# Two Mamba layers and a 16-head attention: C products in two rings, four dA buffers, a reordered attention queue

## The chip, the cores and the metric

The kernel runs on one core of one Trainium2 chip. The metric is the device time of one execution in microseconds. Engines in this text: TensorE (PE in the profile; PEld is its weight load), VectorE (DVE), ScalarE (ACT), Pool (POOL, also GpSimd) and the SP queue, which issues all DMA transfers.

## The reference

Two layers over x of 8 batches x 1024 tokens x 256 features, all float32. Each layer is `x + gate * sublayer(LN(x) * (1 + scale) + shift)`, first with a mixer and then with a feed-forward net whose operands are rounded to FP4 in blocks of 16. In layer 0 the mixer is attention with 16 heads of width 16 and relative positions within 128 (hence tables of 384 columns for each tile of 128 tokens). In layer 1 it is two stacked Mamba layers. The part that the change touches most is this recurrence, over time t for 512 channels and 16 states:

```
dt = softplus(dt @ dt_w + dt_b);   A = -exp(A_log)
dA = exp(dt_t[:, :, None] * A)
h  = dA * h + (dt_t * u_t)[:, :, None] * B_t[:, None, :]
y  = einsum('bdn,bn->bd', h, C_t)
y  = (y + u * Dskip) * silu(z)
```

## The kernel before

`network` runs the stages one after another: modulation, attention (`attention_loop` in it), feed-forward, modulation, `mamba_layer` twice (x2 to x_mid, x_mid to x3), feed-forward. Every engine has its own instruction stream, ordered by hand; semaphores (`wait_ge(sem, value)`) join them.

**Attention loop.** 128 heads (16 x 8 batches), 8 tiles of 128 query rows each. In the round of tile i TensorE computes `scores` of tile i + 1, two position tables of the next head (`table`, L883), the transposes of the probabilities of tile i (`turn`, L899) and the context of tile i - 1 (L918). ScalarE keeps the tables in `tab` (L966) and takes the exponentials (L971). The SP queue stores each table to DRAM (L784) and loads it back skewed by one column a row (`load_skew`, L793), in four parts of two tiles with four DMAs each; `scores` of the next head needs them (L866 stands before them). For each head SP also loads `opnd` (q, kl, kr, L771), a second copy of the first 96 rows of q and kl, `eopnd` (L775), which `table` reads, and `val` (L778). `opnd` of head n + 1 and `eopnd` of head n + 2 are issued at the start of head n.

**Mamba layer.** An item is half a batch (512 tokens); a layer has 16. Of each item, 64 slots s = 16 c + n are run, one for each chunk c of 128 channels and state n. In slot s:

- ScalarE makes dA (exp, L2198) into `dA[:, s % 2]`, in PSUM,
- Pool makes bx = dtu * B (L1921) into one of `RINGS` = 4 SBUF buffers,
- VectorE scans over 512 steps (`tensor_tensor_scan`, L2016) with inputs dA and bx, and writes the state to `hs` (PSUM) or, in the 18 slots of `TIMES_C_POOL`, to `hs_sb` (SBUF),
- one slot later VectorE multiplies the state of slot s - 1 by C (L1976), or three slots later Pool does, in its 18 slots (L1928), both into the ring `g` of 4,
- TensorE adds g to `y_ps` with the identity as weights (L2159), in the order of the slots; VectorE multiplies the sum by silu(z) (`combine`, L1983).

The rest of an item is put into fixed slots by the constants `AT_...`: input projection, convolution, z, x_dbl, dt projections and the softplus of the next item or chunk, output projection and LN of the item before, LN of the item after next (first layer). Softplus of a chunk is six ScalarE instructions in a row (`log_steps`, L2177 to L2184) with buffers v, e, p1, q1 and lnp, one sum on VectorE (L2002) and three products or differences on Pool (L1934, L1937, L1940: e, dt, dtu). The LN of the output is scaled and shifted on VectorE by L2040 and L2044 (in the second layer L2049 and L2053 follow), the LN of the input by L2065 and L2068; Pool adds the residual (L1952). PSUM is full: two banks each for dA, hs, y_ps and ring. `run` unrolls the first and last items and has a loop of two items a round between them, on every engine.

## Time and profile before

| what | us |
|---|---|
| median of 3 runs (10250.23 to 10259.6) | 10254.26 |
| the profiled execution | 10262.97 |
| its span, first to last instruction | 10261.3 |
| busy: TensorE / VectorE / ScalarE / Pool | 8391.0 / 8398.0 / 5633.4 / 4948.9 |
| mean granted TensorE clock | 0.923 |

The span is the time from the first to the last instruction of one execution. An engine is busy while it runs a compute instruction; the time in which such an instruction is held up after its start counts as busy too. Idle time is put down to what ended it. The clock is a share of 2.4 GHz.

### The profile page before, as it was taken

Reading aid. Unit: us, or ns where it says so; the run is one execution under the profiler, and the core shown is the slowest. Engines: PE = TensorE matmul, PEld = TensorE weight load, DVE = VectorE, ACT = ScalarE, POOL = GpSimd, SP = SyncE. Lnnn points to the kernel's source line nnn. Section 1 sums busy time; section 2 is a strip of 40 time slices with the busy share of each in tenths; the row PEclk is TensorE's granted clock in tenths of the full one; section 3 lists DMA queues with packets and bytes.
Section 4 is the critical chain, followed back from the end, with each engine's and each line's share of the span. In section 5 each row is a group of like instructions: output and inputs, shape, how many; then the busy total and the mean of one; then the engine's idle time right before and its main releaser. Section 6 shows DMA issues by size and latency. Waiting matters only on the chain. (4 is left out here: it accounts for less than half of the span.)

```text
span 10261.3 us, 177062 instructions
## 1 busy us (share of the span) xinstructions
PE 8391.0 (82%) x48396; PEld 4841.9 (47%) x48396; DVE 8398.0 (82%) x13204; ACT 5633.4 (55%) x9153; POOL 4948.9 (48%) x4685
## 2 busy tenths in 40 slices
PE   4569899989988888499688888888688888887599
PEld 2236666666666666366333333333233333333366
DVE  4558888888888887699588888888688888888799
ACT  1237777777777776133365555555455555555233
POOL 0000000000000000088488888888598888888487
PEclk7779999999999999699898998898899999999799
DMA  5578888888888888311111111111122221122111
GB/s 178 204 234 281 277 278 279 279 279 278 277 279 277 277 278 261 111 43 42 61 74 76 76 68 55 68 74 75 51 80 84 84 84 71 62 81 80 45 43 40
DMA packets 1218155, 1498.79 MB, mean 146 GB/s; under 512 B 101997, under 2 KB 1073277, under 8 KB 1185000
## 3 DMA queue, kind: packets, MB, share of 16 engines
q1 hardware_dynamic: 1217832, 1495.78, 44.7%
q14 instruction: 279, 2.29, 0.1%
q8 instruction: 44, 0.72, 0.0%
HBM read 932.33 MB, written 564.60 MB: 146 GB/s over the span
## 5 line engine op out<-in xcount | busy, mean ns | idle before, releaser
L2159 PE MATMUL mb_y_ps<-mb_g,ident 128*128 128x512 f32 x4096 | 2227.9, 654 | 589.9 <-DVE mb_g L1976 356.3
L1921 POOL TENSOR_TENSOR mb_bx<-mb_dtu,mb_bc 128x512 f32<-128x512 f32 x2048 | 2569.3, 1282 | 132.7 <-DVE mb_hs L2016 78.6
L2198 ACT ACTIVATE mb_dA<-mb_dt,mb_a_neg 128x512 f32<-128x512 f32 x2048 | 1403.7, 689 | 1854.9 <-DVE mb_hs L2016 1181.4
L1355 POOL MEMSET f_magic<- 128x1 f32 x2 | 0.2, 98 | 3842.8 <-POOLq L127 3842.8
L2159 PEld LDWEIGHTS mb_y_ps<-mb_g,ident 128*128 128x128 f32 x4096 | 789.3, 204 | 1782.9 <-issue 755.4
L966 ACT ACTIVATE at_tab<-at_e_ps 128x384 f32<-128x384 f32 x2064 | 1011.8, 490 | 968.4 <-PE at_e_ps L883 967.4
L1020 DVE TENSOR_REDUCE at_nmax<-at_s_ps 128x1 f32<-128x1024 f32 x1025 | 1255.2, 1225 | 35.2
L899 PE MATMUL at_pT_ps<-ident,at_probs 128*128 128x128 f32 x8192 | 1115.7, 280 | 140.3 <-ACT at_probs L971 131.8
L971 ACT ACTIVATE at_probs<-at_s_ps,at_nmax 128x1024 f32<-128x1024 f32 x1025 | 1140.6, 1113 | 96.2 <-DVE at_nmax L1020 77.0
L899 PEld LDWEIGHTS at_pT_ps<-ident,at_probs 128*128 128x128 f32 x8192 | 920.0, 142 | 403.3 <-ACT at_probs L971 378.1
L2016 DVE TENSOR_TENSOR_SCAN mb_hs<-mb_dA,mb_carry,mb_bx 128x512 f32<-128x512 f32 x736 | 927.7, 1280 | 204.8 <-POOL mb_bx L1921 117.2
L1976 DVE TENSOR_TENSOR mb_g<-mb_hs,mb_bc 128x512 f32<-128x512 f32 x1472 | 994.0, 675 | 69.9 <-PE mb_y_ps L2159 68.6
L2016 DVE TENSOR_TENSOR_SCAN mb_hs<-mb_dA,mb_bx 128x512 f32<-128x512 f32 x736 | 893.6, 1223 | 165.0 <-ACT mb_dA L2198 96.1
L866 PE MATMUL at_s_ps<-at_opnd 105*128 105x512 bf16 (+3 forms) x2818 | 808.8, 327 | 201.9 <-DMA at_skew<-at_tables 199.2
L1018 DVE TENSOR_TENSOR at_s_ps<-at_s_ps,at_skew 128x384 f32<-128x384 f32 (+1 forms) x1025 | 541.2, 528 | 495.6 <-PE at_s_ps L870 375.1
L1928 POOL TENSOR_TENSOR mb_g<-mb_hs_sb,mb_bc 128x512 f32<-128x512 f32 x576 | 736.5, 1279 | 312.6 <-DVE mb_hs_sb L2016 180.2
L1025 DVE COPY at_probsT<-at_pT_ps 128x512 f32<-128x512 f32 x1024 | 697.0, 681 | 0.0
L918 PE MATMUL at_c_ps<-at_probsT,at_val 128*32 128x128 f32 x16384 | 663.9, 280 | 1.6 <-ACT at_probsT L978 1.6
L870 PE MATMUL at_s_ps<-ident,at_skew 128*128 128x128 f32 x2818 | 612.9, 275 | 0.0
L2092 PE MATMUL mb_ring<-mb_xc,mb_diag 128*128 128x512 f32 x1024 | 526.8, 600 | 41.6 <-ACT mb_u L2249 39.0
L918 PEld LDWEIGHTS at_c_ps<-at_probsT,at_val 128*32 128x32 f32 x16384 | 387.4, 109 | 214.6 <-issue 203.9
L866 PEld LDWEIGHTS at_s_ps<-at_opnd 105*128 105x128 bf16 x2818 | 242.8, 98 | 435.2 <-DMA at_skew<-at_tables 223.9
(236 smaller groups left out, 14473.1 us busy)
## 6 DMA issues: line engine op xcount, KB each, us to landing
at_tables<-at_tab SPq DMA_DIRECT2D x2064, 192.0 KB, 3.5
at_skew<-at_tables SPq DMA_DIRECT2D x1030, 256.0 KB, 3.1
mb_bc<-mb_bc_rows SPq DMA_DIRECT2D x256, 1024.0 KB, 6.4
at_skew<-at_tables SPq DMA_DIRECT2D x773, 128.0 KB, 3.5
at_opnd<-at_q_st SPq DMA_DIRECT2D x129, 210.0 KB, 3.4
at_opnd<-at_kl_st SPq DMA_DIRECT2D x129, 210.0 KB, 3.9
at_opnd<-at_kr_st SPq DMA_DIRECT2D x129, 210.0 KB, 5.2
at_eopnd<-at_q_st SPq DMA_DIRECT2D x130, 192.0 KB, 4.3
```

The costliest lines, as they stand in the source:

```text
L866: mm = nc.tensor.matmul(s_ps[:, b, a * P:z * P], opnd[:, u, 0, q], opnd[:, u, side, a * P:z * P], start=True, stop=(len(near) == 0))
L899: mm = nc.tensor.transpose(pT_ps[:, hb, k * P:(k + 1) * P], probs[:, i % 2, c:c + P], ident[:, :])
L918: mm = nc.tensor.matmul(c_ps[lane * VW:(lane + 1) * VW, q:q + P], val[:, h.u, k + lane, :], probsT[:, i0 % 2, (k + lane) * P:(k + lane + 1 ...
L966: nc.scalar.activation(tab[:, e, :], e_ps[:, 0:BAND], ACT.Copy).then_inc(s_tab, 1)
L971: nc.scalar.activation(probs[:, i % 2, :], s_ps[:, i % 2, :], ACT.Exp, bias=nmax[:, i % 2:i % 2 + 1], scale=1.0).then_inc(s_exp, 1)
L1020: nc.vector.tensor_reduce(nmax[:, b:b + 1], s_ps[:, b, :], axis=AX.X, op=ALU.max, negate=True).then_inc(s_max, 1)
L1921: pool.tensor_tensor(bx[:, s % RINGS, :], dtu[:, c, :], bc[:, 0, n, :], ALU.mult).then_inc(s_bx, 1)
L1928: pool.tensor_tensor(g[:, s1 % RINGS, :], state(s1), bc[:, 1, s1 % STATE, :], ALU.mult).then_inc(s_gp, 1)
L1976: nc.vector.tensor_tensor(g[:, s1 % RINGS, :], state(s1), bc[:, 1, n, :], ALU.mult).then_inc(s_g, 1)
L2016: nc.vector.tensor_tensor_scan(state(s), dA[:, s % DA_RING, :], bx[:, s % RINGS, :], initial=carry[:, s:s + 1] if k.u else 0.0, op0=ALU.mu ...
L2159: nc.tensor.matmul(y_ps[:, c % 2, :], ident[:, :], g[:, s1 % RINGS, :], start=False, stop=(n == STATE - 1)).then_inc(s_y, 1)
L2198: nc.scalar.activation(dA[:, s % DA_RING, :], dt[:, c, :], ACT.Exp, scale=a_neg[:, c, n:n + 1]).then_inc(s_dA, 1)
```

## The change

**Attention queue.** `eopnd` is gone: `table` reads rows 0 to 95 of `opnd`, whose three loads have a semaphore each and are issued one head earlier than they were, at tile 6 of head n for head n + 2. Both tables of a tile are stored by one DMA. `load_skew` of a part stands before the table store of the next tile, and `val` moves from tile 0 to tile 2.

**Mamba.** Four dA buffers: slots with s % 4 of 0 and 1 use PSUM, 2 and 3 use `dA_sb` in SBUF. VectorE's products have a ring of 3 (`g_dve`), Pool's one of 2 (`g_pool`); TensorE adds VectorE's one slot later as before, and Pool's five slots later (`SUM_LAG_POOL`), so the order of the sum changes; waits on `s_y` are counted with `summed`. Softplus works in dt[:, c] and dtu[:, c] in place of v and e, lnp becomes p1; ScalarE's six instructions are split over two slots and Pool's three over three. Centring (four instructions) is split into two slots of two. The load of the C rows waits apart from that of the B rows. Slots are moved. The core of the diff:

```diff
-            def store_table(n1, u1, e):
-                ge(sp, s_tab, n1 * NE + e + 1)
-                part = e // 2 // (TT // len(PARTS))
-                sp.dma_start(table_dram[u1, e % 2, e // 2, 0:P, SPAN:SPAN + BAND], tab[:, e, :]).then_inc(s_tw[part], 16)
+            def store_tables(n1, u1, t):
+                ge(sp, s_tab, n1 * NE + 2 * t + 2)
+                part = [t < z for _, z in PARTS].index(True)
+                sp.dma_start(table_dram[u1, :, t, 0:P, SPAN:SPAN + BAND].rearrange("s p u -> p s u"),
+                             tab[:, 2 * t:2 * t + 2, :]).then_inc(s_tw[part], 16)
...
-                load_opnd(n + 1, 1 - u)
-                ge(sp, s_E, (n + 1) * NE)
-                load_eopnd(n + 2, u)
                 for i in range(TT):
-                    for e in range(2 * i, 2 * i + 2):
-                        store_table(n + 1, 1 - u, e)
                     for part, (_, z) in enumerate(PARTS):
-                        if z - 1 + LAG - 1 == i + 1:
+                        if z + 1 == i:
                             load_skew(n + 1, 1 - u, part)
-                        if z - 1 + LAG - 1 == i + 1 + TT:
+                        if z + 1 == i + TT:
                             load_skew(n, u, part)
-                    if i == 0:
+                    if i == TT - 2:
+                        ge(sp, s_S, n * TT + TT)
+                        load_opnd(n + 2, u)
+                    store_tables(n + 1, 1 - u, i)
+                    if i == 2:
                         ge(sp, s_pv, n * TT)
                         load_val(n + 1, 1 - u)
...
-                if e == 0:
-                    ge(pe, s_eop[u1], h.j * 32 + 32)
+                if e < 2:
+                    ge(pe, s_op[e][u1], h.j * 16 + 16)
                 ge(pe, s_tab, n1 * NE + e)
                 side, t = e % 2, e // 2
                 ext = (key_ext, query_ext)[side]
-                mm = nc.tensor.matmul(e_ps[:, 0:BAND], eopnd[:, u1, side, t * P:(t + 1) * P],
+                mm = nc.tensor.matmul(e_ps[:, 0:BAND], opnd[0:ROWS, u1, side, t * P:(t + 1) * P],
...
-AT_DTK, AT_DTK_ACT = (52, 2, 15, 32), (58, 8, 21, 38)
-AT_DTK_DVE, AT_DTK_POOL = (59, 9, 22, 39), (63, 13, 26, 43)
+AT_DTK, AT_DTK_ACT = (52, 2, 15, 32), (56, 8, 21, 38)
+AT_DTK_DVE, AT_DTK_POOL = (58, 11, 23, 40), (59, 12, 24, 41)
...
-AT_Y = (29, 38, 54, 4)
-AT_ONORM = 26
-AT_RES = 44
-AT_OCENTER, AT_OSCALE = 34, 37
-AT_HCENTER, AT_HSCALE = 56, 59
-AT_XIN = 48
-AT_LN = 50
+AT_Y = (29, 38, 54, 7)
+AT_ONORM, AT_OCENTER, AT_OSCALE = 26, (33, 34), 44
+AT_RES, AT_RES_LAST = 47, 50
+AT_XIN = 50
+AT_LN, AT_HCENTER, AT_HSCALE = 53, (58, 59), 61
...
-DA_RING = 2
+DA_RING, DA_PSUM = 4, 2
+G_DVE, G_POOL = 3, 2
...
+def sum_order(s):
+
+    return (s + (SUM_LAG_POOL if s in TIMES_C_POOL else 1), s in TIMES_C_POOL)
...
+def last_summed(c):
+
+    return max(range(c * STATE, (c + 1) * STATE), key=sum_order)
...
+        def decay(s):
+            i = s % DA_RING
+            return dA[:, i, :] if i < DA_PSUM else dA_sb[:, i - DA_PSUM, :]
...
+        def summed(t, s):
+            return t.n * SLOTS + sums_to(s, t.n_static == 0, t.n_static == items - 1)
+
+        def product_read(eng, t, slots, i, ring):
+
+            i = turned_over(i, ring, len(slots))
+            if i >= 0 or t.n_static != 0:
+                t = t if i >= 0 else t.plus(-1)
+                ge(eng, s_y, summed(t, slots[i]))
...
-                            sp.wait_ge(s_y, k.n * SLOTS + (IC - 1) * STATE + n + 4)
                         for i in range(2):
+                            if i == 1 and not first_body(k):
+                                at = (IC - 1) * STATE + n
+                                sp.wait_ge(s_y, summed(k, max(range(at, at + 4), key=sum_order)))
...
+                            p = slots_before(s1, True)
+                            pool.wait_ge(s_scan, t.n * SLOTS + s1 + 1)
+                            product_read(pool, t, by_pool, p, G_POOL)
+                            pool.tensor_tensor(g_pool[:, p % G_POOL, :], state(s1), bc[:, 1, s1 % STATE, :],
...
+                    def rest(t, c):
                         pool.wait_ge(s_ln, t.n * IC + c + 1)
-                        pool.tensor_tensor(e[:, :], q1[:, :], e[:, :], ALU.subtract).then_inc(s_rest, 1)
+                        pool.tensor_tensor(dtu[:, c, :], q1[:, :], dtu[:, c, :], ALU.subtract).then_inc(s_rest, 1)
+
+                    def make_dt(t, c):
                         pool.wait_ge(s_rest, t.n * IC + c + 1)
                         pool.wait_ge(s_vchain, t.n * IC + c + 1)
-                        pool.tensor_tensor(dt[:, c, :], v[:, :], e[:, :], ALU.subtract).then_inc(s_dt, 1)
-                        ge(pool, s_bx, (t.n - 1) * SLOTS + (c + 1) * STATE)
+                        pool.tensor_tensor(dt[:, c, :], dt[:, c, :], dtu[:, c, :], ALU.subtract).then_inc(s_dt, 1)
+
+                    def make_dtu(t, c):
                         pool.wait_ge(s_dt, t.n * IC + c + 1)
                         pool.tensor_tensor(dtu[:, c, :], dt[:, c, :], u[:, t.u, c, :], ALU.mult).then_inc(s_dtu, 1)
-                    if scan and s in AT_DTK_POOL[1:]:
-                        make_dtu(k, AT_DTK_POOL.index(s))
+                    for i, step in enumerate((rest, make_dt, make_dtu)):
+                        if scan and s - i in AT_DTK_POOL[1:]:
+                            step(k, AT_DTK_POOL.index(s - i))
+                        if head and s - i == AT_DTK_POOL[0]:
+                            step(k.plus(1), 0)
...
-                    nc.vector.tensor_tensor(g[:, s1 % RINGS, :], state(s1), bc[:, 1, n, :], ALU.mult).then_inc(s_g, 1)
+                    d = slots_before(s1, False)
+                    product_read(dve, t, by_dve, d, G_DVE)
+                    nc.vector.tensor_tensor(g_dve[:, d % G_DVE, :], state(s1), bc[:, 1, n, :], ALU.mult).then_inc(s_g, 1)
...
-                dve.wait_ge(s_y, t.n * SLOTS + (c + 1) * STATE)
+                dve.wait_ge(s_y, summed(t, last_summed(c)))
...
-                nc.vector.scalar_tensor_tensor(v[:, :], v[:, :], 0.0, lnp[:, :], ALU.max, ALU.add).then_inc(s_vchain, 1)
+                nc.vector.scalar_tensor_tensor(dt[:, c, :], dt[:, c, :], 0.0, p1[:, :], ALU.max, ALU.add).then_inc(s_vchain, 1)
...
-                        nc.vector.tensor_tensor_scan(state(s), dA[:, s % DA_RING, :], bx[:, s % RINGS, :],
+                        nc.vector.tensor_tensor_scan(state(s), decay(s), bx[:, s % RINGS, :],
...
+                        if s1 not in TIMES_C_POOL:
+                            d = slots_before(s1, False)
+                            pe.wait_ge(s_g, t.n * TC_DVE + d + 1)
+                            nc.tensor.matmul(y_ps[:, c % 2, :], ident[:, :], g_dve[:, d % G_DVE, :],
+                                             start=False, stop=(s1 == last_summed(c))).then_inc(s_y, 1)
+                    if s >= SUM_LAG_POOL and scan or s < SUM_LAG_POOL and tail:
+                        lag = s - SUM_LAG_POOL
+                        t, s1 = (k, lag) if lag >= 0 else (b, SLOTS + lag)
                         if s1 in TIMES_C_POOL:
-                            pe.wait_ge(s_gp, t.n * TC_POOL + slots_before(s1 + 1, True))
-                        else:
-                            pe.wait_ge(s_g, t.n * TC_DVE + slots_before(s1 + 1, False))
-                        nc.tensor.matmul(y_ps[:, c % 2, :], ident[:, :], g[:, s1 % RINGS, :],
-                                         start=False, stop=(n == STATE - 1)).then_inc(s_y, 1)
+                            c, p = s1 // STATE, slots_before(s1, True)
+                            pe.wait_ge(s_gp, t.n * TC_POOL + p + 1)
+                            nc.tensor.matmul(y_ps[:, c % 2, :], ident[:, :], g_pool[:, p % G_POOL, :],
+                                             start=False, stop=(s1 == last_summed(c))).then_inc(s_y, 1)
...
+                    ge(act, s_dA, (t.n - 1) * SLOTS + (c + 1) * STATE)
+                    ge(act, s_bx, (t.n - 1) * SLOTS + (c + 1) * STATE)
...
+                    nc.scalar.activation(dt[:, c, :], src_ps, ACT.Identity, bias=cols[:, 1, c:c + 1])
+                    nc.scalar.activation(dtu[:, c, :], src_ps, ACT.Abs, bias=cols[:, 1, c:c + 1]).then_inc(s_dpc, 1)
                     act.wait_ge(s_dpc, m + 1)
-                    step = Steps(act, s_achain, m * 2)
-                    step(nc.scalar.activation(e[:, :], e[:, :], ACT.Exp, scale=-1.0))
-                    step(nc.scalar.activation(p1[:, :], e[:, :], ACT.Identity, bias=one[:, :]))
+                    nc.scalar.activation(dtu[:, c, :], dtu[:, c, :], ACT.Exp, scale=-1.0).then_inc(s_achain, 1)
+
+                def log_steps(t, c):
+
+                    m = t.n * IC + c
+                    act.wait_ge(s_achain, m * 2 + 1)
+                    ge(act, s_vchain, m)
+                    ge(act, s_rest, m)
+                    nc.scalar.activation(p1[:, :], dtu[:, c, :], ACT.Identity, bias=one[:, :]).then_inc(s_achain, 1)
+                    act.wait_ge(s_achain, m * 2 + 2)
                     nc.scalar.activation(q1[:, :], p1[:, :], ACT.Identity, bias=minus_one[:, :])
-                    nc.scalar.activation(lnp[:, :], p1[:, :], ACT.Ln).then_inc(s_ln, 1)
...
-                        nc.scalar.activation(dA[:, s % DA_RING, :], dt[:, c, :], ACT.Exp,
+                        nc.scalar.activation(decay(s), dt[:, c, :], ACT.Exp,
                                              scale=a_neg[:, c, n:n + 1]).then_inc(s_dA, 1)
 
                     if scan and s in AT_DTK_ACT[1:]:
-                        log_steps(k, AT_DTK_ACT.index(s), 0)
+                        exp_steps(k, AT_DTK_ACT.index(s), 0)
+                    if scan and s - 1 in AT_DTK_ACT[1:]:
+                        log_steps(k, AT_DTK_ACT.index(s - 1))
```

## Rows read from the trace of the kernel before

**Rows 1.** Windows of attention and both Mamba layers; columns in its first line.
```profile
core 0: us, PE busy (x) PEld busy (x) DVE busy (x) ACT busy (x) POOL busy (x), PEclk, DMA share, GB/s
...
2000.00:2500.00 500.00, 451.92 (x5036) 331.96 (x5034) 407.69 (x602) 355.45 (x565) 0.00 (x0) 0.99 0.89 279
...
5550.60:7083.20 1532.60, 1278.72 (x2816) 543.10 (x2816) 1361.72 (x1904) 898.45 (x1407) 1352.91 (x1134) 0.91 0.18 70
7757.60:9278.40 1520.80, 1253.07 (x2818) 534.18 (x2816) 1343.52 (x1767) 867.11 (x1356) 1352.73 (x1090) 0.93 0.21 78
```

**Rows 2.** Instructions of two tiles: ns min/median/max, first and last start.
```profile
L784 SPq DMA_DIRECT2D at_tables<-at_tab x2064: 319/373/1252, 637.1 to 4071.5; - x188
...
L1976 DVE TENSOR_TENSOR mb_g<-mb_hs,mb_bc x1472: 655/675/694, 5050.3 to 9536.8; 128x512 f32<-128x512 f32 x184
```

**Rows 3.** Waits of the whole run: total us, times, longest.
```profile
PE at_s_ps L866 <- DMA at_skew<-at_tables: 199.2, 145, 6.3
...
DVE mb_hs L2016 <- POOL mb_bx L1921: 181.4, 146, 6.3
...
DVE mb_hs L2016 <- ACT mb_dA L2198: 178.8, 110, 2.6
...
PE at_pT_ps L899 <- ACT at_probs L971: 131.8, 421, 0.6
...
DVE mb_g L1976 <- PE mb_y_ps L2159: 68.6, 85, 2.7
```

**Rows 4.** Timeline of the SP queue and of TensorE in one head: start, us.
```profile
2019.62 0.36 SPq L771 DMA_DIRECT2D at_opnd<-at_q_st  x1
...
2023.17 2.44 SPq L793 DMA_DIRECT2D at_skew<-at_tables  x4
...
2029.88 0.45 PE L866 MATMUL at_s_ps<-at_opnd 105*128 105x512 bf16 x2 [1.64 <-DMA at_skew<-at_tables]
```

**Rows 5.** Instructions of the output store of the first layer's loop, one an item.
```profile
L1868 SPq MOVE x_mid<-mb_o_sb x12: 29/29/29, 5550.6 to 7083.2; - x12
```

**Rows 6.** Groups, 5550.6 to 7083.2: busy us, mean ns | idle before.
```profile
L1921 POOL TENSOR_TENSOR mb_bx<-mb_dtu,mb_bc 128x512 f32<-128x512 f32 x705 | 884.4, 1281 | 47.8 <-DVE mb_hs L2016 23.3 <-issue 22.6 <-POOL mb_dtu L1940 1.5
...
L1976 DVE TENSOR_TENSOR mb_g<-mb_hs,mb_bc 128x512 f32<-128x512 f32 x506 | 341.9, 676 | 25.4 <-PE mb_y_ps L2159 24.6
L2016 DVE TENSOR_TENSOR_SCAN mb_hs<-mb_dA,mb_bx 128x512 f32<-128x512 f32 x263 | 319.7, 1223 | 59.5 <-ACT mb_dA L2198 36.4 <-POOL mb_bx L1921 22.1
L2016 DVE TENSOR_TENSOR_SCAN mb_hs<-mb_dA,mb_carry,mb_bx 128x512 f32<-128x512 f32 x243 | 306.9, 1281 | 76.6 <-POOL mb_bx L1921 44.9 <-ACT mb_dA L2198 30.8
...
L1937 POOL TENSOR_TENSOR mb_dt<-mb_v,mb_e 128x512 f32<-128x512 f32 x44 | 65.4, 1485 | 3.4
...
L2002 DVE SCALAR_TENSOR_TENSOR mb_v<-mb_v,mb_lnp 128x512 f32<-128x512 f32 x44 | 43.4, 987 | 0.0
```

**Rows 7.** Timeline of VectorE and Pool around L2040, first layer.
```profile
5667.77 4.84 DVE L2040 TENSOR_TENSOR mb_o_sb<-mb_o_sb,mb_ln 128x1024 f32<-128x1024 f32 x1
5667.80 3.73 POOL L1921 TENSOR_TENSOR mb_bx<-mb_dtu,mb_bc 128x512 f32<-128x512 f32 x3
```

**Rows 8.** Timeline of VectorE and Pool around L2049 and L2053, second layer.
```profile
7566.03 2.28 DVE L2049 TENSOR_TENSOR mb_o_sb<-mb_o_sb,mb_xin 128x1024 f32<-128x1024 f32 x1
...
7567.19 2.24 POOL L1934 TENSOR_TENSOR mb_e<-mb_q,mb_e 128x512 f32<-128x512 f32 x1
...
7569.43 1.20 DVE L2053 TENSOR_TENSOR mb_o_sb<-mb_o_sb,mb_mod 128x1024 f32<-128x1024 f32 x1
7569.51 2.23 POOL L1937 TENSOR_TENSOR mb_dt<-mb_v,mb_e 128x512 f32<-128x512 f32 x1
```

**Rows 9.** DMA issues of the page: KB each, median us to landing.
```profile
at_eopnd<-at_q_st SPq DMA_DIRECT2D x130, 192.0 KB, 4.3
```

**Rows 10.** Windows of 3 us, columns as in rows 1: TensorE's clock falls.
```profile
5718.00:5721.00 3.00, 1.12 (x2) 0.30 (x2) 3.00 (x4) 0.32 (x1) 1.19 (x1) 1.00 1.02 418
...
5724.00:5727.00 3.00, 1.49 (x2) 0.00 (x0) 3.00 (x4) 0.52 (x1) 2.78 (x3) 0.50 0.73 287
```

More of the change, by code:

```diff
@@ L743, in attention_loop @@
         c_ps = pb("c_ps", [P, BANK])
-        s_op = [sem(f"opnd_loaded{u}") for u in range(2)]
-        s_eop = [sem(f"eopnd_loaded{u}") for u in range(2)]
+        s_op = [[sem(f"{n}_loaded{u}") for u in range(2)] for n in ("q", "kl", "kr")]
         s_val = [sem(f"val_loaded{u}") for u in range(2)]
@@ L837, in _ @@
                 ge(sp, s_ctx[u], 16 * (heads // 2))
-            ge(sp, s_op[0], 48 * (heads // 2 + 1))
+            for k in range(3):
+                for u in range(2):
+                    ge(sp, s_op[k][u], 16 * (heads // 2 + 1))
             ge(sp, s_val[0], 16 * (heads // 2 + 1))
-            for u in range(2):
-                ge(sp, s_eop[u], 32 * (heads // 2 + 1))
+            for part, (a, z) in enumerate(PARTS):
+                ge(sp, s_tw[part], 16 * (z - a) * (heads + 1))
             for part in range(len(PARTS)):
@@ L1619, with sums_to, turned_over @@
 TC_DVE, TC_POOL = slots_before(IC * STATE, False), slots_before(IC * STATE, True)
+def sum_order(s):
+    return (s + (SUM_LAG_POOL if s in TIMES_C_POOL else 1), s in TIMES_C_POOL)
+def sums_to(s, first=False, last=False):
+    at, pool = sum_order(s)
+    n = 0
+    for i in range(IC * STATE):
+        i_at, i_pool = sum_order(i)
+        n += (i_at, i_pool) <= (at, pool)
+        if not first:
+            n -= (i_at - IC * STATE, i_pool) > (at, pool)
+        if not last:
+            n += (i_at + IC * STATE, i_pool) <= (at, pool)
+    return n
+def last_summed(c):
+    return max(range(c * STATE, (c + 1) * STATE), key=sum_order)
+def turned_over(i, ring, count):
+    return i - ring if i >= ring else max(range(i % ring, count, ring)) - count
 EXP_LN = "natural_log_exp_and_others"
@@ L1819, in state @@
             return hs[:, slots_before(s1, False) % 2, :]
+        def decay(s):
+            i = s % DA_RING
+            return dA[:, i, :] if i < DA_PSUM else dA_sb[:, i - DA_PSUM, :]
+        by_dve = [s for s in range(SLOTS) if s not in TIMES_C_POOL]
+        by_pool = [s for s in range(SLOTS) if s in TIMES_C_POOL]
+        def summed(t, s):
[5 more added lines that the diff above has]
+                ge(eng, s_y, summed(t, slots[i]))
         def run(eng, body):
@@ L1946, in body @@
                         norm_scale(t, 1, s_ors)
-                    if tail and s == AT_RES:
+                    if tail and s == (AT_RES_LAST if last else AT_RES):
                         t = k.plus(-1)
@@ L1957, in body @@
                         norm_scale(t, 0, s_hrs)
-                    if head and s == AT_DTK_POOL[0]:
-                        make_dtu(k.plus(1), 0)
             run(pool, body)
@@ L2261, in body @@
                     if head and s == AT_DTK_ACT[0]:
-                        log_steps(a, 0, 1)
-                    if tail and s == AT_OCENTER:
+                        exp_steps(a, 0, 1)
+                    if head and s == AT_DTK_ACT[0] + 1:
+                        log_steps(a, 0)
+                    if tail and s in AT_OCENTER:
+                        half = AT_OCENTER.index(s)
                         act.wait_ge(s_ors, b.n + 1)
-                        center(o_sb, 1).then_inc(s_ocen, 1)
-                    if ahead and first and s == AT_HCENTER:
-                        t = k.plus(2)
+                        center(o_sb, 1, half).then_inc(s_ocen, 1)
+                    if ahead and first and s in AT_HCENTER:
+                        t, half = k.plus(2), AT_HCENTER.index(s)
                         act.wait_ge(s_hrs, t.n + 1)
-                        center(src, 0).then_inc(s_hcen, 1)
+                        center(src, 0, half).then_inc(s_hcen, 1)
             run(act, body)
```

58 lines of the change are left out of this document (22 added, 36 removed).

## The prediction

> **What bounds the kernel now.** I read the time by stage first: busy times in windows [rows 1], and the first and last start of one instruction of each stage [rows 2], by which the attention loop runs from 637 to 4071 us and the two Mamba layers from 5,050 to 9,537. In attention TensorE is busy 451.9 of 500 us at clock 0.99, and DMA holds a share of 0.89; in Mamba VectorE and Pool are both busy for close to nine tenths, and TensorE for 83% at clock 0.91. So each stage has its own limit.
>
> Attention: TensorE's idle time is nearly all two waits [rows 3], 199.2 us for the shifted tables' loads (skew) and 131.8 us for the exponentials. Over 128 heads the first is 1.55 us a head. The timeline [rows 4] shows the place: right before the four skew loads of 2023.17 the queue issues five operand loads (the first at 2019.62), and TensorE stands 1.64 us until 2029.88.
>
> Mamba: the x_mid store's register move is executed 12 times from 5550.6 to 7083.2 [rows 5], so 11 items (two per batch) take 1532.6 us, 139.3 each; in the second layer the same stretch is 1520.8 [rows 1], / 11 = 138.3. Mean 138.8, 32 items in all. Per item VectorE is busy 1361.7 / 11 = 123.8 and Pool 1352.9 / 11 = 123.0 [rows 1]. Neither is full, so I asked what stands between them. VectorE's waits over the whole run [rows 3] are 181.4 us for bx, 178.8 for dA and 68.6 for y_ps. The groups [rows 6] and two timelines [rows 7, 8] show something that the waits view doesn't: VectorE operations whose two inputs both lie in SBUF never run beside a Pool operation. The LN product L2040 (1024 elements) starts at 5667.77, takes 4.84 us, and ends 1.1 us after Pool's run of three bx (5667.80 + 3.73); the same size takes 1.20 us at L2053, which got in first, and then Pool's dt product took 2.23 us where Pool's product of that size averages 1.28 (L1921). L2049 and Pool's rest product (2.28 and 2.24) show both sides again. The softplus sum L2002, also two SBUF inputs, averages 987 ns where half of 1.20 would be 600. The scans (dA in PSUM, bx in SBUF) and the C products (state in PSUM) run with Pool busy nine tenths of the time, and their means are 1223, 1281 and 676 ns: nothing stretches them.
>
> So the real sum of a Mamba item is of time that excludes other time. Pool's own work is about 121 us (123.0 less some 2 in which it was stood off: (1485 - 1281) ns x 4 at L1937, the rest spread). VectorE's operations with two SBUF inputs are 4 sums of 0.6 and 4 row operations of 1.20: 7.2 us. Together 128.2 of 138.8; the other 10.6 us neither of the two runs.
>
> **The change, part by part.**
>
> *Four dA buffers, two of them in SBUF.* This decides. `decay(s)` gives PSUM for s % 4 in 0, 1 and `dA_sb` for 2, 3. So 32 of an item's 64 scans now read dA and bx both from SBUF. No row shows such a scan. Nearest are the two-SBUF operations of the same engine [rows 6 to 8], which excluded Pool whole, and on the other side the scans with one SBUF input, which excluded nothing. What the change moves is where an input lies, and by that the first rows are the nearer ones; the scan's own kind, nearer to the second, tells only how long it takes. I take the first: each scan holds Pool off for its 1.25 us (mean of 1223 and 1281), or waits for Pool. 32 x 1.25 = 40.0 us, and the sum is 128.2 + 40.0 = 168.2 us. Bounds: nothing (the scan doesn't exclude), and 40.0 plus poorer overlap.
>
> How much idle time of both is left? Of today's 10.6, dA waits are 178.8 / 32 = 5.6, and four buffers remove them; I keep 4.3 for the starts of items and of loop rounds. 168.2 + 4.3 = 172.5 us, 33.7 more than now; x 32 = +1,078 us. Check on VectorE alone: about 117 us of work not held up plus waits; 172.5 leaves it 55 us to wait, 1.7 us for each two-SBUF scan, between the 0.6 of a half-run Pool product and the 3.7 that L2040 waited. Low end: no idle time at all and scans of 1.20 us, 166.6, +890. High end: all of today's idle kept and 4 us more where Pool has filled its four bx and VectorE runs alone, 183, +1,414.
>
> The Trainium skill, page "SBUF — State Buffer", section "Who interferes with whom", states that a VectorE instruction with two SBUF inputs contends with a Pool instruction that reads SBUF, the later one blocking until the other ends, and doesn't contend with at most one SBUF input. The trace agrees for the tensor products and sums. By that rule the scans cost the 40.0 us above; by a reading of only the waits view, where the dA wait is 5.6 us an item, the same edit would gain up to 179 us.
>
> *C products in rings of their own, Pool's summed five slots late.* Same number of products and matmuls. TensorE no longer stands at Pool's product before it sums VectorE's; VectorE's 68.6 us for y_ps go. They lie inside the idle time above, which I have already cut; with Pool and the scans as the limit I price it at nothing more. If that cover is gone (first rival) it is worth up to 2.1 us an item. The B and C loads wait apart on the SP queue; B of rows 4 on stands behind the C wait of the rows before, which comes up to five slots later. The first use of rows 4 to 7 is slot 4 of the next item, and Pool is then slower than now. Nothing.
>
> *Softplus in dt's and dtu's buffers, split over two slots on ScalarE and three on Pool; centring in halves; slots spread.* The same instructions, none added: six on ScalarE, one on VectorE, three on Pool for each channel. The sum on VectorE still has two SBUF inputs. ScalarE's burst of six, which now delays a dA, is broken up; that is the dA wait again, counted once. L2040 moves from slot 37 to 44. Its 3.6 us of standing are Pool's working time, so moving it doesn't change the sum. Nothing.
>
> *Attention queue.* Two operand loads a head go, 192 KB each (a median of 4.3 us to land for one) [rows 9], 16 table stores become 8 of twice the size, and the three operand loads leave the place before the skew loads for a place one head earlier, at tile 6. Bytes: 393 KB less at 279 GB/s [rows 1] is 1.4 us a head; the stall is 1.55. The two agree, and are one gain, not two. After it the exponentials are next: where TensorE stalls now, ScalarE catches up, and a wait of some 0.3 us comes back. I take 1.2 us x 128 = 150 us. Bounds: 199 (the stall goes, nothing comes) and 40 (the table stores of 384 KB land later and the skew loads are still late). New waits: the first table of a head needs its q operand, issued about two tiles (6 us) before, against 4 us to land. Hidden, by 1 to 2 us.
>
> **Sum.** The profiled execution took 10,262.97 us, 9 above the median of 10,254. +1,078 - 150 = +928; on the median 11,182, rounded 11,180. Own range of this case: +890 - 200 to +1,414 - 40, so 10,940 to 11,630.
>
> **The rivals.**
>
> *Scans with two SBUF inputs run beside Pool.* This one ends on the other side. For it: no row shows such a scan excluding Pool, and a scan takes nearly twice a product's time for as many elements (1223 against 676 ns), so that both reads might fit one port. Against: the tensor operations above. Then the dA waits (5.6) and y_ps waits (2.1) go, at most 7.7 an item, with Pool's 128.2 plus loop starts as the floor; I take 5.5 x 32 = 176, with attention 326: about 9,930. It decides where the scans cost less than some 10 us an item (150 / 32 + 5.5), a quarter of the 40. Chance 0.16.
>
> *TensorE's clock falls and it becomes the limit.* Clock 0.50, the lower level of 1.2 GHz, came in the window from 5724 after TensorE had been busy 1.12 of 3 us from 5718 on [rows 10]. With items a quarter longer its share of busy time falls from 83% to below 70%. Its 116 us at 0.91 (1278.7 / 11) are 151 at a mean clock of 0.70 (hidden), 192 at 0.55 (20 more than 172.5, x 32 = +620: 11,800). Chance 0.06.
>
> *The parts cancel.* Exclusion is partial, near the 10 us of the first rival: within 20 us of 10,254. Chance 0.03.
>
> **How the numbers follow.** My case 0.75, clock 0.06: slower 0.81. Faster 0.16. Within 0.2% (20 us, about what a measurement tells) 0.03. The range holds my case and most of the clock's: 10,850 to 11,900; the faster rival is left out.
>
> **What would show it.** Right: Scans on `dA_sb` average well over 1.25 us, or bx and the Pool products well over 1.28; items take about 172 us; dA waits of VectorE fall to nearly nothing; TensorE's wait for skew falls from 199 to under 60 us, and heads take some 1.2 us less than the (4071 - 637) / 128 = 26.8 of now. Wrong: durations of bx and of scans as now. Then the item is at or under 138 us and the first rival holds. If durations are longer but the item is under 160, Pool's idle time took the exclusion.

## The result, and the profile after

The kernel got slower: 10,600.5 us (median, 10,595.2 to 10,602.1) against 10,252.2 for the kernel before beside it; ratio 1.0338, interval 1.032 to 1.0356. That is +348 us where +928 was predicted. The sign and the mechanism hold, the sizes of four terms don't. Two windows of the kernel after (columns as in [rows 1]), the middle of attention and 11 Mamba items of the first layer, and the stores that mark the items and the attention:

```profile
2000.00:2500.00 500.00, 482.72 (x5386) 348.61 (x5385) 436.56 (x644) 377.38 (x603) 0.00 (x0) 1.00 0.88 280
5402.70:7119.10 1716.40, 1345.78 (x2817) 534.86 (x2816) 1606.39 (x1907) 901.77 (x1407) 1701.57 (x1134) 0.89 0.17 62
```

```profile
L1910 SPq MOVE x_mid<-mb_o_sb x12: 29/29/29, 5402.7 to 7119.1; - x12
L1910 SPq MOVE x<-mb_o_sb x12: 29/29/38, 7879.0 to 9581.4; - x12
L778 SPq DMA_DIRECT2D at_tables<-at_tab x1032: 359/390/815, 638.9 to 3854.1; - x172
```

The item goes from 138.8 to 155.4 us (1716.4 / 11 = 156.0 and 1702.4 / 11 = 154.8), x 32 = +531 us. Attention's table stores now end at 3854 and not at 4071 [rows 2]: 217 us less. (531 - 217 = 314; the other 34 of the 348 us are not located in a stage.) Pool is busy 1701.57 of 1716.40 us, 99%: it is the bound, and nothing hides what it loses. The groups by form in those 11 items tell what it loses, and when (busy, mean ns | idle before):

```profile
L1965 POOL TENSOR_TENSOR mb_bx<-mb_dtu,mb_bc 128x512 f32<-128x512 f32 x705 | 1126.5, 1620 | 0.0
L1972 POOL TENSOR_TENSOR mb_g_pool<-mb_hs_sb,mb_bc 128x512 f32<-128x512 f32 x198 | 327.3, 1653 | 0.0
L2064 DVE TENSOR_TENSOR_SCAN mb_hs<-mb_dA_sb,mb_bx 128x512 f32<-128x512 f32 x125 | 255.5, 2050 | 16.5 <-POOL mb_bx L1965 15.4
L2064 DVE TENSOR_TENSOR_SCAN mb_hs<-mb_dA,mb_bx 128x512 f32<-128x512 f32 x140 | 169.7, 1222 | 24.2 <-POOL mb_bx L1965 23.6
```

The same scan takes 2050 ns with its decays in SBUF and 1222 with them in PSUM, as before [rows 6]; Pool's product grew from 1281 ns to 1620. One exclusion in the timeline of the kernel after (start, duration):

```profile
5429.20 1.71 POOL L1977 TENSOR_TENSOR mb_dtu<-mb_q,mb_dtu 128x512 f32<-128x512 f32 x1
...
5429.72 2.29 DVE L2064 TENSOR_TENSOR_SCAN mb_hs<-mb_dA_sb,mb_carry,mb_bx 128x512 f32<-128x512 f32 x1
5430.88 2.18 POOL L1965 TENSOR_TENSOR mb_bx<-mb_dtu,mb_bc 128x512 f32<-128x512 f32 x1
```

The scan first stands behind Pool's operation of before (it starts at 5429.72, the other ends at 5429.20 + 1.71 = 5430.91), then runs while the next Pool product stands: 2.18 us where an unhindered one takes 1.27, so 0.9 lost and not the scan's 1.25.

### The profile page after: what moved, and what is told of

The parts are those of the page before. It is cut to its first block and busy times, and to the rows that moved or that the text cites. A ratio compares the mean times of both kernels' runs of the same rounds, so it can differ in the third digit from the quotient of the medians.

```text
span 10593.4 us, 174238 instructions
## 1 busy us (share of the span) xinstructions
PE 8635.9 (82%) x48396; PEld 4793.6 (45%) x48396; DVE 9096.6 (86%) x13204; ACT 5622.4 (53%) x9153; POOL 5938.2 (56%) x4685
## 5 line engine op out<-in xcount | busy, mean ns | idle before, releaser
L1965 POOL TENSOR_TENSOR mb_bx<-mb_dtu,mb_bc 128x512 f32<-128x512 f32 x2048 | 3276.0, 1622 | 4.1 <-DVE mb_hs L2064 3.5
L2206 PE MATMUL mb_y_ps<-mb_g_dve,ident 128*128 128x512 f32 x2944 | 1792.9, 701 | 1061.8 <-DVE mb_g_dve L2024 1058.2
L2206 PEld LDWEIGHTS mb_y_ps<-mb_g_dve,ident 128*128 128x128 f32 x2944 | 530.9, 208 | 2136.5 <-DVE mb_g_dve L2024 1900.6
L2261 ACT ACTIVATE mb_dA_sb<-mb_dt,mb_a_neg 128x512 f32<-128x512 f32 x1024 | 730.2, 719 | 1251.7 <-DVE mb_hs L2064 874.1
L2261 ACT ACTIVATE mb_dA<-mb_dt,mb_a_neg 128x512 f32<-128x512 f32 x1024 | 702.0, 688 | 1048.5 <-DVE mb_hs L2064 675.2
L894 PE MATMUL at_pT_ps<-ident,at_probs 128*128 128x128 f32 x8192 | 1116.2, 279 | 101.3 <-ACT at_probs L966 81.8
L2024 DVE TENSOR_TENSOR mb_g_dve<-mb_hs,mb_bc 128x512 f32<-128x512 f32 x1472 | 986.9, 670 | 0.0
L1972 POOL TENSOR_TENSOR mb_g_pool<-mb_hs_sb,mb_bc 128x512 f32<-128x512 f32 x576 | 965.5, 1676 | 5.8 <-DVE mb_hs_sb L2064 5.8
L2064 DVE TENSOR_TENSOR_SCAN mb_hs<-mb_dA_sb,mb_carry,mb_bx 128x512 f32<-128x512 f32 x352 | 705.1, 2015 | 57.0 <-POOL mb_bx L1965 51.4
L2064 DVE TENSOR_TENSOR_SCAN mb_hs<-mb_dA_sb,mb_bx 128x512 f32<-128x512 f32 x352 | 703.1, 2003 | 54.9 <-POOL mb_bx L1965 50.9
L2214 PE MATMUL mb_y_ps<-mb_g_pool,ident 128*128 128x512 f32 x1152 | 679.1, 675 | 0.0
L2064 DVE TENSOR_TENSOR_SCAN mb_hs<-mb_dA,mb_carry,mb_bx 128x512 f32<-128x512 f32 x384 | 485.8, 1280 | 82.2 <-POOL mb_bx L1965 79.4
```

What stands on the lines that cost most here:

```text
L894: mm = nc.tensor.transpose(pT_ps[:, hb, k * P:(k + 1) * P], probs[:, i % 2, c:c + P], ident[:, :])
L1965: pool.tensor_tensor(bx[:, s % RINGS, :], dtu[:, c, :], bc[:, 0, n, :], ALU.mult).then_inc(s_bx, 1)
L1972: pool.tensor_tensor(g_pool[:, p % G_POOL, :], state(s1), bc[:, 1, s1 % STATE, :], ALU.mult).then_inc(s_gp, 1)
L2024: nc.vector.tensor_tensor(g_dve[:, d % G_DVE, :], state(s1), bc[:, 1, n, :], ALU.mult).then_inc(s_g, 1)
L2064: nc.vector.tensor_tensor_scan(state(s), decay(s), bx[:, s % RINGS, :], initial=carry[:, s:s + 1] if k.u else 0.0, op0=ALU.mult, op1=ALU.a ...
L2206: nc.tensor.matmul(y_ps[:, c % 2, :], ident[:, :], g_dve[:, d % G_DVE, :], start=False, stop=(s1 == last_summed(c))).then_inc(s_y, 1)
```

## Experiments: what an SBUF scan costs

The runs stand in several groups, and the kernel before took a median of 10,213 to 10,271 us beside them; so kernels of different groups are compared by their ratios to it. Where items of different groups are compared, up to 58 us / 32 = 1.8 us of an item can be the group's.

**Two dA buffers, all else of after.**

```diff
-DA_RING, DA_PSUM = 4, 2
+DA_RING, DA_PSUM = 2, 2     (no dA_sb)
```

> The kernel after with two dA buffers, both in PSUM, as before; all its other edits stay. Theory A (the 32 scans an item whose decays and addends both lie in SBUF hold Pool off, about 0.95 us each, and Pool is the bound): an item falls from 155.4 us to between 128 (Pool's own work and the 8 other operations) and 139 (the item before, if the waits for dA return in full), so 32 items give back 525 to 877 us: 9,725 to 10,075 us. Rival B (the slots, the rings or the new order of the sums lengthen the item, and the SBUF scans do not): the item stays near 155 us and the kernel near 10,600. Rival C (both, half and half): 10,250 to 10,400.

9,839.95 us against 10,238.83: ratio 0.9609 (0.9593 to 0.9626). Theory A holds, B and C fall: without the SBUF decays the change makes the kernel 3.9% faster. The item is 1451.8 / 11 = 132.0 us.

**One of two, or both of two dA buffers in SBUF; three buffers with one there.** `DA_RING, DA_PSUM = 2, 1`, then `2, 0`, then `3, 2` with `DA_BUF = tuple(s % 3 ...)`, the last slot in buffer 1: 32, 64 and 21 SBUF scans of an item's 64.

> The kernel after with two dA buffers, one in PSUM and one in SBUF: as many SBUF scans (32 an item) as with four buffers, but ScalarE can run ahead by two only. Theory A (only the place of the decays counts): item near 155 us, 10,550 to 10,700. Rival D (the run-ahead of four buffers brings the collisions, or with two buffers VectorE's waits spread the scans so that they find Pool idle): item under 148 us, under 10,400.

> The kernel after with two dA buffers, both in SBUF: 64 SBUF scans an item. Theory A: 32 more exclusions of 0.95 us for each of 32 items, +973 us on the run with 32: about 11,550 (11,350 to 11,700). Rival E (Pool loses the whole 1.25 us of a scan, as the prediction had it): +1,280, about 11,880. Rival F (an exclusion costs much less where scans already queue behind one another): under 11,200.

> The kernel after with three dA buffers, two in PSUM and one in SBUF: 21 SBUF scans of 64. Theory A, with Pool as the bound and 0.88 us lost for each exclusion (11,511 less 10,607 over 32 scans and 32 items): 10,607 less 11 x 0.88 x 32 = 10,297 us. On the straight line between none (9,840) and 32 (10,607) it would be 10,343. Rival: only the closeness of SBUF scans counts, the single ones find Pool idle: under 10,150.

| SBUF scans of 64 | buffers | us | ratio to before (interval) | item, first layer |
|---|---|---|---|---|
| 0 | 2 | 9,839.95 | 0.9609 (0.9593 to 0.9626) | 132.0 |
| 21 | 3 | 10,289.27 | 1.0076 (1.006 to 1.0093) | 146.7 |
| 32 | 2 | 10,606.61 | 1.0356 (1.0338 to 1.0373) | 156.3 |
| 32 (after) | 4 | 10,600.49 | 1.0338 (1.032 to 1.0356) | 156.0 |
| 64 | 2 | 11,510.57 | 1.1235 (1.1216 to 1.1254) | 184.4 |

With 32 SBUF scans, two buffers and four give the same time: how far ScalarE can run ahead counts for nothing there (rival D falls), where the decays lie counts for all. (What four buffers in PSUM would give was not tried: PSUM is full.) From 32 to 64 it is 904 us for 32 x 32 = 1024 more scans, 0.88 us each, so rivals E (1,280 us more) and F (under 11,200) fall. Below 32 a scan costs less (767 / 1024 = 0.75 on the mean from none to 32); Pool is not yet full with none (95% below), which is the likely reason. The run with 21 excludes its rival (under 10,150), but its ratio lies between those of the other two forecasts and doesn't part them. The windows of 11 items for none, 32 and 64, one line from each kernel:

```profile
5314.20:6766.00 1451.80, 1242.78 (x2818) 522.48 (x2816) 1344.85 (x1907) 891.27 (x1406) 1376.81 (x1134) 0.94 0.19 74
```

```profile
5397.20:7116.30 1719.10, 1334.60 (x2817) 545.30 (x2816) 1602.61 (x1907) 904.24 (x1406) 1694.39 (x1134) 0.89 0.16 62
```

```profile
5509.00:7537.00 2028.00, 1446.13 (x2817) 579.95 (x2816) 1853.77 (x1907) 915.29 (x1406) 2013.18 (x1134) 0.83 0.14 53
```

Pool's column is 95%, 98.6% and 99.3% of the window.

**The exclusion by itself.** A stage of its own ahead of the kernel before, each operation 128 x 512 float32; the core of it:

```python
stage(None, True)                     # 48 Pool products
stage(lambda i: scan(a, i), False)    # 48 scans, decays in SBUF
stage(lambda i: scan(a, i), True)     # both
stage(lambda i: scan(aps, i), True)   # both, decays in PSUM
stage(lambda i: product(a, i), True)
stage(lambda i: product(aps, i), True)
```

> The kernel before with a stage ahead of it that has no other work: 48 products of Pool alone, 48 scans of VectorE alone, then 48 of both side by side, with the scan's decays in SBUF and in PSUM, and the same with VectorE's product in place of the scan. Its durations, not its time, are the result. Theory A (an operation of VectorE with two SBUF inputs and one of Pool exclude each other for most of the scan): side by side a pair takes about 2.2 us (1.27 of Pool and 0.95 of the scan), 106 us for 48, and Pool's records grow to about 2.2 us; with the decays in PSUM both keep their 1.27 and 1.23 us, 61 us for 48. The product: 1.27 + 0.4 with two SBUF inputs, 1.27 with one. Theory E (the whole record is lost): 2.5 us a pair, 120 us. Rival G (no exclusion; the long scans of the kernel after have another cause): 61 us in each case.

The timeline of this stage; each row is a run of 48 with its whole duration:

```profile
6.20 58.60 POOL L2317 TENSOR_TENSOR pb_po<-pb_pa,pb_pb 128x512 f32<-128x512 f32 x48 [4.67 <-PEq L2297]
65.16 53.66 DVE L2291 TENSOR_TENSOR_SCAN pb_ops<-pb_a,pb_b 128x512 f32<-128x512 f32 x48 [59.56 <-PEq L2297]
119.13 101.68 POOL L2317 TENSOR_TENSOR pb_po<-pb_pa,pb_pb 128x512 f32<-128x512 f32 x48 [54.32 <-ACTq L2297]
119.14 102.75 DVE L2291 TENSOR_TENSOR_SCAN pb_ops<-pb_a,pb_b 128x512 f32<-128x512 f32 x48 [0.32 <-PEq L2297]
222.20 58.60 POOL L2317 TENSOR_TENSOR pb_po<-pb_pa,pb_pb 128x512 f32<-128x512 f32 x48 [1.39 <-ACTq L2297]
222.22 53.62 DVE L2291 TENSOR_TENSOR_SCAN pb_ops<-pb_aps,pb_b 128x512 f32<-128x512 f32 x48 [0.32 <-PEq L2297]
281.14 79.59 POOL L2317 TENSOR_TENSOR pb_po<-pb_pa,pb_pb 128x512 f32<-128x512 f32 x48 [0.33 <-ACTq L2297]
281.15 80.13 DVE L2294 TENSOR_TENSOR pb_ops<-pb_a,pb_b 128x512 f32<-128x512 f32 x48 [5.32 <-PEq L2297]
361.60 58.67 POOL L2317 TENSOR_TENSOR pb_po<-pb_pa,pb_pb 128x512 f32<-128x512 f32 x48 [0.86 <-ACTq L2297]
361.61 28.80 DVE L2294 TENSOR_TENSOR pb_ops<-pb_aps,pb_b 128x512 f32<-128x512 f32 x48 [0.33 <-PEq L2297]
```

Beside scans with two SBUF inputs Pool needs 101.68 us in place of 58.60: (101.68 - 58.60) / 48 = 0.90 us an exclusion, near theory A's 0.95; the 120 us of theory E and the 61 of G don't come. The scan loses more, (102.75 - 53.66) / 48 = 1.02 us. With the decays in PSUM both run as if alone. Beside VectorE's products it is 0.44 us with two SBUF inputs and nothing with one. A scan's time back to back is 53.66 / 48 = 1.12 us, its record 1.2: neither is what it costs Pool. The Trainium skill, page "SBUF — State Buffer", section "Who interferes with whom", states that a VectorE instruction with two SBUF inputs contends with a Pool instruction that reads SBUF; these rows agree, for scans too. It calls what the two share an exclusive lock. Measured, a pair takes 101.68 / 48 = 2.12 us; alone, back to back, the two take 58.60 / 48 = 1.22 and 1.12 us, so 0.22 us of a pair still overlap.

## Experiments: attention

**The attention loop of after alone**, in the kernel before (that part of the diff and nothing else).

> The kernel before with the attention loop of after and nothing else. If the attention's gain is its own: 10,252 minus 217 = 10,035 us, and the Mamba items at 138.8 us as before. Rival: the gain is in part of the profiled execution only, or what follows the attention takes it back: 10,100 to 10,250.

10,042.71 us, 0.9801 (0.9785 to 0.9818): about 200 us. Attention's own share is 220 us by its table stores (below); the Mamba items are 0.7 us longer than before in both layers (140.0 and 139.0 us), about the 20 us between, for a reason that stays open.

**Its bytes back** (the same number of bytes as before, loaded into a buffer that nothing reads), and **before with its bytes out** (95 of the 96 rows of the second loads are left out, so most tables come from old operands):

```diff
+        again = sb("again", [ROWS, 2, T], BF16)
...
                         load_opnd(n + 2, u)
+                        ge(sp, s_again, (n + 1) * 32)
+                        load_again(n + 2)     # q and kl, 96 rows each
```

> The attention loop of after alone (10,043 us; 0.9801 of before), and the 393 KB a head that before loaded a second time loaded again into a buffer that nothing reads. Theory K (the attention gains because these bytes are gone: 1.4 us a head by row 9 and its like): the gain is lost, 10,180 to 10,240 us, 0.995 to 1.0 of before. Theory L (it gains by the order of the queue: nothing stands ahead of the skewed loads now, and the operands come a head early): 0.980 to 0.984 of before. Both: in between.

```diff
-            def load_eopnd(n, u):
+            def load_eopnd(n, u, rows=1):
...
-                    sp.dma_start(eopnd[:, u, k, :], st[bass.ds(n, 1), 0:ROWS, :]...
+                    sp.dma_start(eopnd[0:rows, u, k, :], st[bass.ds(n, 1), 0:rows, :]...
```

> The kernel before, in which the second loads of q and kl take one row in place of 96 for each head (the other rows of the buffer keep what the first two heads left, so most tables are computed from old operands): the bytes are gone, the two issues, their waits and their place in the queue stay. Theory K: most of the attention's gain comes, 0.980 to 0.985 of before. Theory L: none, 0.997 to 1.0.

0.9853 (0.9836 to 0.9869) and 0.9873 (0.9856 to 0.9889). So both theories hold in part. By the first and last table stores, attention lasts 3434.4 us before [rows 2], 3295.6 with the new order and the old bytes (-139), 3310.9 with the old order and few bytes (-124), 3214.8 with both, the attention loop of after alone (-220). Each alone would take more than half; together they overlap by some 43 us. "Order" is here all of the loop's edit but the bytes, the table stores joined in pairs too; its parts weren't tried apart. TensorE's waits from 1500 to 3500 us (total, times, longest), in the first, the second and the third of these kernels:

```profile
PE at_s_ps L866 <- DMA at_skew<-at_tables: 111.1, 80, 2.5
PE at_pT_ps L899 <- ACT at_probs L971: 77.7, 249, 0.3
```

```profile
PE at_pT_ps L904 <- ACT at_probs L976: 50.1, 157, 0.3
PE at_e_ps L888 <- DMA at_opnd<-at_q_st: 49.0, 71, 1.5
PE at_s_ps L871 <- DMA at_skew<-at_tables: 3.6, 11, 0.9
```

```profile
PE at_pT_ps L899 <- ACT at_probs L971: 82.5, 266, 0.3
PE at_s_ps L866 <- DMA at_skew<-at_tables: 53.1, 86, 1.8
```

Taking the operand loads from ahead of the skewed loads ends the skew wait, even with all bytes; but then the bytes make q of the next head late instead (49.0 us). Fewer bytes in the old order halve the skew wait. The wait for the exponentials (at_pT_ps) falls with the order, to 50.1 us, and not with the bytes, 82.5. In after the waits for loads are small:

```profile
PE at_pT_ps L894 <- ACT at_probs L966: 51.1, 160, 0.3
PE at_e_ps L878 <- DMA at_opnd<-at_q_st: 7.0, 14, 0.9
PE at_s_ps L861 <- DMA at_skew<-at_tables: 0.2, 1, 0.2
```

## Experiments: the Mamba edits that were priced at nothing

Without SBUF decays the other Mamba edits are worth 0.9801 - 0.9609 = 1.9%. The kernel of this section is after with two dA buffers in PSUM.

**The order of the sums** (TensorE adds Pool's products one slot behind, in slot order again, the rings apart):

```diff
-SUM_LAG_POOL = 5
+SUM_LAG_POOL = 1
```

> The kernel after with two dA buffers in PSUM, and TensorE adding Pool's products one slot behind the scan, in slot order, as before; the rings stay apart. The run with the new order took 9,839.95 us. Theory H (the 203 us that the Mamba layers gained without the SBUF scans come from TensorE no longer waiting for Pool's product with VectorE's queued behind it): the gain goes, 10,000 to 10,060. Rival I (it comes from the spread slots): within 20 us of 9,840. In between, both.

9,726.86 us, 0.9524 (0.9508 to 0.9539). I had expected a loss or nothing; it is faster by 0.85%: the new order *costs* some 87 us, so both theories miss. The item is 1419.9 / 11 = 129.1 us, 2.9 less, though in a group in which the kernel before ran 26 us faster (0.8 us an item). Pool's waits in 11 items with the new order, and then with slot order:

```profile
POOL mb_g_pool L1971 <- PE mb_y_ps L2213: 24.2, 24, 4.1
POOL mb_bx L1964 <- DMA mb_bc<-mb_bc_rows: 16.2, 10, 2.3
POOL mb_o_sb L2000 <- DVE mb_o_sb L2091: 13.1, 11, 1.2
POOL mb_dt L1981 <- DVE mb_dt L2049: 7.9, 11, 0.9
```

```profile
POOL mb_dt L1981 <- DVE mb_dt L2049: 23.7, 33, 1.0
POOL mb_o_sb L2000 <- DVE mb_o_sb L2091: 13.1, 11, 1.2
POOL mb_bx L1964 <- DVE mb_hs L2063: 8.0, 6, 2.7
```

A product added late holds its buffer and its C rows late: Pool waits 2.2 us an item for its ring of two and 1.5 for rows of B and C, and both go with slot order, of which only `SUM_LAG_POOL` differs; that the lag works through these two waits is read from them. (In after they are gone too, because Pool is late itself.) The softplus wait grows by 1.4 and eats part of it.

**One ring again** (on the kernel with slot order; `g[:, s1 % RINGS, :]` and `ge(eng, s_y, m - RINGS + 1)` as before):

> The run with the sums in slot order (two dA buffers in PSUM, 0.9524 of before), and the products with C of both engines in one ring of four again, as before: of the Mamba edits the spread slots and the softplus in the buffers of dt are left. Rival I (the slots and the softplus bring the 2.8% that this run has over the attention alone): 0.952 to 0.957. Theory M (the rings apart bring it, since a product of VectorE no longer waits for the sum of one of Pool): 0.972 to 0.980. Items: 129.1 us by I, 137 to 140 by M.

0.9527 (0.9511 to 0.9542): the rings apart bring nothing that shows, theory M falls, and the gain must lie in the slots, the softplus or the loads of B and C.

**Balance.** 16 C products on Pool in place of 18, in the new order and then in slot order (`s * 16 // (IC * STATE)`), and Pool's softplus steps a slot later (`AT_DTK_POOL = (60, 13, 25, 42)`):

> The kernel after with two dA buffers in PSUM, and 16 of the 64 products with C on Pool in place of 18. Pool was busy 95% of such an item (125.2 of 132.0 us) and VectorE 93% (122.3). If Pool bounds it: 2.6 us less an item, 9,840 less 82 = 9,760. If VectorE does: 1.4 us more, 9,885. If they bound it together, within 30 us of 9,840.

> The same run with 16 of the 64 products with C on Pool in place of 18. Pool was busy 124.2 and VectorE 123.5 of 129.1 us an item. If Pool bounds it: 2.5 us less, 0.9447 of before. If VectorE does: 1.4 us more, 0.957. In the new order of the sums the same edit went from 0.9609 to 0.9564.

> The run with the sums in slot order, with Pool's three softplus steps a slot later. In that run Pool waited 23.7 us in 11 items (2.15 us each) for VectorE's step of the softplus, its largest wait. If this wait goes and Pool bounds the item: 2.1 us less an item, 9,727 less 69 = 9,660, 0.946 of before. If VectorE bounds it (busy 123.5 of 129.1 us) or another wait takes its place: within 20 us of 9,727.

In this order 0.9564 (0.9548 to 0.958), 0.9518 (0.9499 to 0.9537) and 0.9544 (0.9528 to 0.956). Two products fewer help by 0.45% where Pool waits for buffers, and no more than the measurement tells where it doesn't: neither forecast for one bound came (0.9447 if Pool, 0.957 if VectorE), so the two bound the item together there, as far as this run tells. The later softplus steps gain nothing either.

**Which spreading?** On the kernel with slot order: ScalarE's softplus in one slot, its centrings in one slot each, Pool's three steps in one slot, all three together, and then every step in the slot of before as well.

```diff
-                    if scan and s - 1 in AT_DTK_ACT[1:]:
+                    if scan and s in AT_DTK_ACT[1:]:
...
-                    if tail and s in AT_OCENTER:
-                        half = AT_OCENTER.index(s)
+                    if tail and s == AT_OCENTER[1]:     (both halves)
...
-                        if scan and s - i in AT_DTK_POOL[1:]:
+                        if scan and s - 2 in AT_DTK_POOL[1:]:
...
-AT_Y = (29, 38, 54, 7)
-AT_ONORM, AT_OCENTER, AT_OSCALE = 26, (33, 34), 44
+AT_Y = (29, 38, 54, 4)
+AT_ONORM, AT_OCENTER, AT_OSCALE = 26, (33, 34), 37     (and the others alike)
```

> The run with the sums in slot order (0.9524 of before), and ScalarE's softplus in one slot again: its six operations of 0.61 to 0.72 us one behind the other, as before, in place of three and three with a dA between them. Theory N (ScalarE's long stretches delay the dA that VectorE waits for: 67.1 us in 11 items before, 23.0 in the run with slot order, and what VectorE is late by Pool is late by too): 4 softplus an item, 2 us or more back in each item, 0.958 to 0.966 of before. Rival O (the slots of the other steps do it): 0.951 to 0.955.

> The same run with both centerings in one slot each (four operations of 0.59 us together, as before, in place of two and two). Theory N: two places an item with 1.2 us more in a row: at most 1 to 2 us an item, 0.955 to 0.959 of before. Rival O: 0.951 to 0.955.

> The run with the sums in slot order (0.9524 of before), and Pool's three steps of the softplus (1.25 us each or more) in one slot again, the last of their three, as before, in place of one in each of three slots. Theory Q (3.8 us of Pool in a row, four times an item, delay the product with B that VectorE's next scan waits for, beyond what the ring of four covers): 1 us or more a time, 4 us an item, 0.962 to 0.975 of before. Rival O (other steps' slots): 0.950 to 0.956.

> The same run with ScalarE's softplus, its centerings and Pool's three steps each in one slot. If the spreading is what counts, and only together: 0.965 to 0.98 of before (0.9801 is the kernel without any Mamba edit). If each does what it does alone: the sum of the three single changes. Rival O: 0.950 to 0.956, and the gain lies in where the other steps stand.

> The run with ScalarE's and Pool's steps bunched and the sums in slot order (0.9576 of before), and every step in the slot of before: VectorE's last product with the gate in slot 4 in place of 7, its scaling in 37 in place of 44, the others one to three slots earlier. Rival O (where the steps stand is the gain): 0.972 to 0.984. Theory R (the slots do nothing; the softplus that works in the buffers of dt, and the loads that wait for less, are the gain): 0.955 to 0.960.

| on the kernel with slot order (0.9524) | ratio to before (interval) |
|---|---|
| ScalarE's softplus in one slot | 0.9528 (0.9509 to 0.9546) |
| centrings in one slot each | 0.9507 (0.9486 to 0.9527) |
| Pool's three steps in one slot | 0.9576 (0.9561 to 0.9592) |
| all three | 0.9576 (0.956 to 0.9592) |
| all three, and every step in its slot of before | 0.9759 (0.9743 to 0.9775) |

Theory N falls in the new slots: breaking up ScalarE's bursts is worth nothing there, though the prediction named them as what delays dA. In the old slots it wasn't tried. Spreading Pool's three steps is worth 0.5%, and where the steps stand 1.8%, measured with all three bunched. Waits in 11 items with the old slots, Pool's, then VectorE's:

```profile
POOL mb_g_pool L1971 <- DVE mb_hs_sb L2063: 74.9, 37, 3.0
POOL mb_bx L1964 <- issue: 21.9, 5, 4.6
```

```profile
DVE mb_hs L2063 <- ACT mb_dA L2260: 66.3, 40, 2.6
DVE mb_hs L2063 <- POOL mb_bx L1964: 52.5, 34, 5.0
```

With the new slots, all bunched, the first is 10.8 us, the dA wait 33.1 and the bx wait 33.2. As these waits read, in the old slots VectorE falls behind now and then, Pool stands for its late scans, and VectorE then stands for Pool's late bx. Which of the moved steps does it wasn't tried alone and stays open, as does the 0.4% between 0.9759 and the 0.9801 of attention alone (the softplus in dt's buffers, the loads of B and C that wait for less, the rings at old slots; there Pool also waited 48.1 us in 11 items for its product's buffer, and doesn't here).

The fastest are those with two dA buffers in PSUM and sums in slot order: 0.951 to 0.953 of before, with intervals that overlap, against 1.0338 for after.

## Why the prediction was wrong in size

**Sign and mechanism: right.** The SBUF scans exclude Pool, Pool becomes the bound, the clock rival doesn't come (TensorE busy 78% of the item, clock 0.89). VectorE's waits for dA vanish; in the 11 items of the kernel after it waits for bx alone:

```profile
DVE mb_hs L2064 <- POOL mb_bx L1965: 80.6, 113, 1.6
DVE mb_hs_sb L2064 <- POOL mb_bx L1965: 25.7, 42, 1.2
```

The first rival needed under 10 us an item; it is 28. The prediction's own sign, "longer durations but an item under 160", came (155.4), and its reading is right in part: of the 28.8 us that scans take from Pool an item grew by 16.6, and the rest came out of Pool's idle time, 15.8 us of an item before (138.8 - 123.0) and 1.3 after.

**The term that failed first, and the largest: "each scan holds Pool off for its 1.25 us", 32 x 1.25 = 40.0.** Measured alone 0.90, in the kernel 0.88: 28.8 us an item. The row was there to be read: in [rows 8] the product of 1.20 us cost Pool's step 2.23 - 1.28 = 0.95, and I took the record for the cost. The eight other operations, 7.2 in the sum, cost less in the same way: by 0.44 for the four sums (the measured product; an estimate) and 0.95 for the four row operations, 5.6.

**The second: "I keep 4.3" of idle time.** Pool idles 14.8 us in 11 items, 1.3 each. A bound engine with full rings ahead and behind keeps nearly none, also at item and round starts. With these three, 121 + 28.8 + 5.6 + 1.3 = 156.7, against 155.4 measured. The 1.3 between them isn't resolved. The prediction had 172.5: 17.1 too much, x 32 = 547 us, of which the scans' term is 11.2 x 32 = 358. Attention adds 67, and the 34 us that no stage showed take off again: 580, by which the prediction missed.

**The third: attention, 150 for 217**, past the upper bound of 199. That bound counted the skew wait alone. It goes (199.2 to 8.5 us over the run), and the wait for the exponentials falls as well, 131.8 to 81.8, where the prediction had it grow. It falls with the order alone (81.6 with the old bytes, 135.1 in the old order with few bytes); which part of the order does it wasn't tried. "The two agree, and are one gain" is half right: bytes and order overlap by 43 us of 263.

**"Nothing" for rings, order, slots.** In after the sum above needs no term for them; they weren't taken out of it one by one. Without SBUF decays the rings are worth nothing, the new order of the sums costs 0.85%, the new slots gain 1.8% and Pool's steps in three slots 0.5%. The prediction's first rival gave all that lies behind the dA and y_ps waits 5.5 us an item; in the kernel with no SBUF decays and sums in slot order more was to be had, 10.9 us by the items (140.0 us with attention alone, 129.1 here, in different groups) and 8.9 by the ratios (0.9801 - 0.9524 of 10,252 us, / 32). As the waits with old and new slots read, the idle time was in chains of lateness between engines, more than in the one releaser that a wait names.

## What to carry on

Before a buffer moves from PSUM to SBUF, count which operations of VectorE would then have both inputs in SBUF beside a busy Pool, and price each by what it takes from Pool (the difference of Pool's run with and without), not by its own record. When an engine becomes the bound, let its idle time go to nearly zero in the sum. An edit that looks worth nothing behind a bound can count once the bound is removed (here 2.8%, more than attention's 2.0): run it both ways before it is judged.
